# Score stage of a two-layer-type graph network: the pick of one block in 25 moves from a VectorE product to a TensorE mask and a VectorE maximum

## What was changed

VectorE now writes `hi_hot0` as 1 in the 24 wrong blocks and 0 in the right one. `shut16` is a bf16 diagonal of -1e30. In each group a first matmul, `shut16` times that mask broadcast over the two heads (400 columns), starts the bank; the 24 matmuls of the scores add to it. VectorE then takes the maximum over the blocks straight from each bank into `sj_part`, where it multiplied and summed before. The wait of VectorE for `hots_in` goes. `order.settle()` opens each half. The tile of zeros is half as long, and the zeroing matmul of the first stage is bf16.

```diff
             order.step(V.tensor_scalar(ident16[:], iota_row[:], iota_col[:, 0:1], None, ALU.is_equal))
+            order.step(V.tensor_scalar(shut16[:], iota_row[:], iota_col[:, 0:1], -BIG, ALU.is_equal, ALU.mult))
...
-                                    ALU.is_equal).then_inc(hots_made, 1)
+                                    ALU.not_equal).then_inc(hots_made, 1)
...
+                        nc.tensor.matmul(bank(4 + q % LH, P, G * HEADS * NB).rearrange("p (u h b) -> p u h b", u=G, h=HEADS), shut16[:],
+                                         hots_n[q // 2][1][:, q % 2, :].rearrange("p (u b) -> p u b", u=G).unsqueeze(2)
+                                         .to_broadcast([P, G, HEADS, NB]), start=True, stop=True, skip_group_check=True)
                         for u in range(G):
                             for k in range(3):
                                 mm = nc.tensor.matmul(bank(4 + q % LH, P, HEADS * NB, u * HEADS * NB),
                                                       hots_n[q // 2][0][:, q % 2, u * P:(u + 1) * P],
                                                       s_src3[:, k, :, :].rearrange("p h b -> p (h b)"),
-                                                      start=(k == 0), stop=(k == 2))
+                                                      start=False, stop=True, skip_group_check=True)
...
-                with order.loop(NG // LB, 4) as i:
+                with order.loop(NG // LB, 2) as i:
                     for half in range(2):
+                        order.settle()
                         for q in range(half * LH, half * LH + LH):
                             dve.wait_ge(sj_done, l * NG + i * LB + q + 1)
-                            if q % 2 == 0:
-                                dve.wait_ge(hots_in[q // 2], l * (32 * (NG // LB)) + i * 32 + 32)
-                            V.tensor_tensor(
-                                sj_picked[:, q % LH, :, :, :],
-                                bank(4 + q % LH, P, G * HEADS * NB).rearrange("p (u h b) -> p u h b", u=G, h=HEADS),
-                                hots_n[q // 2][1][:, q % 2, :].rearrange("p (u b) -> p u b", u=G).unsqueeze(2)
-                                .to_broadcast([P, G, HEADS, NB]), ALU.mult).then_inc(sj_read, 1)
+                            V.tensor_reduce(sj_part[:, :, (q % LH) * G:(q % LH + 1) * G].rearrange("p h t -> p t h"),
+                                            bank(4 + q % LH, P, G * HEADS * NB).rearrange("p (u h b) -> p u h b", u=G, h=HEADS),
+                                            AX, ALU.max).then_inc(sj_read, 1)
                         dve.wait_ge(sj_read, l * NG + i * LB + half * LH + LH + LB)
-                        order.link(V.tensor_reduce(sj_part[:].rearrange("p h t -> p t h"),
-                                                   sj_picked.rearrange("p q u h b -> p (q u) h b"), AX, ALU.add))
```

More of the change, by code:

```diff
@@ L103 @@
 LH = LB // 2
-PER_LAYER = 138
+PER_LAYER = 112
 FILL_ROWS = SL // P // 16
@@ L175, in build_gnn @@
         ones = sb("ones", [P, P])
-        zeros = sb("zeros", [P, BANK])
+        zeros = sb("zeros", [P, BANK // 2])
         nothing16 = sb("nothing16", [P, P], BF16)
@@ L190, in build_gnn @@
         ident16 = sb("ident16", [P, P], BF16)
+        shut16 = sb("shut16", [P, P], BF16)
         iota_blk = sb("iota_blk", [P, NB])
@@ L905, in zero_acc @@
                 for k in range(NBANK):
-                    mm = nc.tensor.matmul(bank(k, P, PER_BANK * ACC), zeros[:, 0:P], zeros[:, 0:PER_BANK * ACC],
+                    mm = nc.tensor.matmul(bank(k, P, PER_BANK * ACC), nothing16[:], zeros[:].bitcast(BF16)[:, 0:PER_BANK * ACC],
                                           start=True, stop=True)
@@ L1133, in attend @@
                 for k in range(NBANK):
-                    nc.tensor.matmul(bank(k, P, PER_BANK * ACC), nothing16[:], zeros[:, 0:BANK // 2].bitcast(BF16)[:, 0:PER_BANK * ACC],
+                    nc.tensor.matmul(bank(k, P, PER_BANK * ACC), nothing16[:], zeros[:].bitcast(BF16)[:, 0:PER_BANK * ACC],
                                      start=True, stop=True)
```

## What the kernel has to compute

```python
def _gat_layer(x, src_f, dst_f, edge_attr_full, W, b, eW, eb, att):   # called 5 times
    edge_emb = (edge_attr_full @ eW.T + eb).reshape(-1, HEADS, C)
    xt = x @ W
    x_j = xt[src_f].reshape(-1, HEADS, C) + edge_emb
    x_i = xt[dst_f].reshape(-1, HEADS, C)
    alpha = (jnp.concatenate([x_i, x_j], axis=-1) * att[None]).sum(-1)
    alpha = jax.nn.leaky_relu(alpha, NEG_SLOPE)
    amax = jax.ops.segment_max(alpha, dst_f, num_segments=N)[dst_f]
    ex = jnp.exp(alpha - amax)
    denom = jax.ops.segment_sum(ex, dst_f, num_segments=N)[dst_f] + 1e-16
    a = ex / denom
    out = jax.ops.segment_sum(x_j * a[..., None], dst_f, num_segments=N)
    return out.mean(axis=1) + b
```

## The kernel as it stood

| what | value |
|---|---|
| time, median of 3 runs | 7033.22 us (7022.24 to 7033.42) |
| the profiled execution | 7022.86 us, span 7021.0 us |
| PE busy | 5077.5 us (72%) |
| DVE busy | 4494.5 us (64%) |
| POOL busy | 5017.4 us (71%) |
| ACT busy | 1336.0 us (19%) |
| score matmuls, L1089 | x12480, 414.4 us busy |
| score product, L1548 | x520, median 565 ns |
| score sum, L1554 | x130, median 1821 ns |
| gathers of the attention layers, L589 into `ring` | x3320, 3230.3 us busy, 995.6 us idle before them, of it 990.3 us "issue" |

### One profiled run, no edit

How to read it: one execution, slowest core, us unless ns; L and a number is a source line. 1 busy time by engine, 2 the same in 40 slices (tenths; PEclk the granted TensorE clock), 3 DMA queues, 4 the chain that set the end, 5 groups by cost and what they waited for, 6 DMA issues and landing times.

```text
span 7021.0 us, 163348 instructions
## 1 busy us (share of the span) xinstructions
PE 5077.5 (72%) x53982; PEld 4742.8 (68%) x53983; DVE 4494.5 (64%) x11837; ACT 1336.0 (19%) x3098; POOL 5017.4 (71%) x5358
## 2 busy tenths in 40 slices
PE   4655555455444479997689976899967999679996
PEld 3544444344434468996689975799847999568996
DVE  8555555699988785554765556755558555486554
ACT  0000000055444312221022210122111222102221
POOL 0777777477777677776777776777767777677775
PEclk9555555555555589997799986899968999689997
DMA  4222222566666567785668765688746878467885
GB/s 90 63 69 69 72 71 69 137 219 220 205 197 205 188 184 250 250 260 153 189 216 261 249 215 152 191 263 257 242 129 181 259 247 259 137 191 243 256 258 163
DMA packets 829410, 1321.60 MB, mean 188 GB/s; under 512 B 327766, under 2 KB 485808, under 8 KB 827455
## 3 DMA queue, kind: packets, MB, share of 16 engines
q1 hardware_dynamic: 450534, 531.56, 23.7%
q10 hardware_dynamic: 215617, 528.74, 23.2%
q0 software_dynamic: 162656, 253.67, 14.8%
HBM read 1124.10 MB, written 189.31 MB: 187 GB/s over the span
## 4 chain that ended last, share of the span: by engine, by line
POOL 41%; issue 19%; PE 19%; DVE 11%; DMA 8%; DVEq 1%; ACT 0%; SPq 0%; POOLq 0%; ACTq 0%
POOL ring L589 18%; POOL area L589 11%; POOL slots L559 11%; PE ps L951 9%; PE ps L929 5%; DMA onehot<-onehot_dram 4%; DVE sj_part L1554 3%; DVE picked_n L1548 3%; PE ps L1054 1%; DMA hi_hot_n<-hihot_dram 1%; PE ps L967 1%; DVE total_all L1609 1%; PE ps L1075 1%; DMA fill_dram<-empty_fill 1%; PE ps L960 0%
## 5 line engine op out<-in xcount | busy, mean ns | idle before, releaser
L589 POOL DMA_INDIRECT ring<-tab,idx_stage x3320 | 3230.3, 973 | 995.6 <-issue 990.3
L951 PE MATMUL ps<-h_parts,x_masks 128*128 128x192 bf16 x14000 | 1442.9, 251 | 0.0
L929 PE MATMUL ps<-sums_in,onehot 128*128 128x100 f32 x8320 | 1147.2, 286 | 306.1 <-DVE sums_in L1657 181.4
L929 PEld LDWEIGHTS ps<-sums_in,onehot 128*128 128x128 f32 x8320 | 1048.3, 199 | 340.4 <-issue 338.0
L951 PEld LDWEIGHTS ps<-h_parts,x_masks 128*128 128x128 fp8e4 x14000 | 1182.5, 100 | 13.6 <-issue 1.1
L589 POOL DMA_INDIRECT area<-tab,idx_stage x832 | 806.4, 969 | 250.2 <-issue 249.4
L559 POOL DMA_INDIRECT slots<-payload,pos x806 | 797.5, 989 | 234.9 <-issue 223.3
L1638 DVE TENSOR_TENSOR sums_in<-ea_in_sb,ps 128x256 f32<-128x256 f32 x520 | 220.0, 423 | 1145.9 <-PE ps L929 685.0
L1653 DVE TENSOR_TENSOR ps<-ring,ps 128x192 f32<-128x192 f32 (+2 forms) x1880 | 582.4, 310 | 263.9 <-DMA ring<-tab,idx_stage 231.3
L951 PE MATMUL ps<-h_parts,last_mask 128*128 128x192 bf16 x7000 | 726.3, 252 | 0.0
L887 PE MATMUL ps<-nothing 128*128 128x1 bf16 x1407 | 246.0, 175 | 599.6 <-DVE ea_turned L1437 211.9
(11 more groups left out here) (307 smaller groups left out, 6710.3 us busy)
## 6 DMA issues: line engine op xcount, KB each, us to landing
onehot<-onehot_dram SPq DMA_DIRECT2D x520, 512.0 KB
x_masks<-mask_dram ACTq DMA_DIRECT2D x550, 400.0 KB
last_mask<-mask_dram ACTq DMA_DIRECT2D x275, 400.0 KB
mask_dram<-mask_sb ACTq DMA_DIRECT2D x168, 400.0 KB
lo_hot_n<-lohot_dram SPq DMA_DIRECT2D x260, 256.0 KB
onehot_dram<-area ACTq DMA_DIRECT2D x104, 512.0 KB
ring<-tab,idx_stage POOLq DMA_INDIRECT x3320
row_in<-rows_dram SPq DMA_DIRECT2D x75, 704.0 KB
```

The lines of the kernel that those rows point to most:

```text
L589: pool.indirect_dma_start(ring_rows[:, starts[j] + n, :], None, table, bass.IndirectOffsetOnAxis(ap=idx_stage[:, t:t + 1], axis=0),).then_ ...
L929: return nc.tensor.matmul(ps[:].rearrange("p k c -> p (k c)")[:, bass.ds(off, sums_in.shape[1])], onehot, sums_in, start=False, stop=True, ...
L951: mm = nc.tensor.matmul(pe_rows(k), masks_sb[k % MASKS][:, b, :], h_parts[:, :, b, :], start=(b == 0), stop=(b == NB - 1), skip_group_chec ...
```

## Measured

About level: a run takes 0.28% less time than it did.

The changed kernel takes 7013.98 us (median of 9 runs, 7011.55 to 7018.37) against 7034.77 us of the kernel before in the same 9 rounds (7022.24 to 7041.36). The ratio is 0.9972, with a 95% interval of 0.9961 to 0.9982: faster by about 20 us. The profiled execution took 7013.5 us, its span is 7011.6 us.

A forecast was written before the change was run, and what follows sets the result against it. The prediction took GpSimd, with its gathers, to bound the layer alone once its wait for staged indices was nearly gone: 7033 - 29 gives about 7004 us, 8 times in 10 between 6990 and 7030 us.

The forecast's parts named there:

- VectorE sets the pace of the old score stage: Middle of a score stage before the change: VectorE is busy 27.4 of 30 us, and eight groups take 8.90 us.
- Eight groups take 7.4 us in the new stage, limited by DMA: Score stage: DMA rising from 215 to 257 GB/s makes the turn 7.4 us, saving about 15 us a layer.
- the 6.4 us that the prediction worked out for it: Score stage: TensorE's estimated turn of eight groups with the added matmuls at the full clock, 4 x 1.6 us.
- The estimate for VectorE, 5.5 us: Score stage: VectorE's turn of eight groups without its two long sums falls to an estimated 5.5 us.
- Little of it reaches the end: Attention layers: GpSimd gathers without a pause, so the shorter score stage can give back only its 31.5 us of waits.
- 29 us come back: GpSimd's wait for the second quarter's first staged indices, 31.5 us over five layers: some 29 us of it is saved.
- The way to slower, TensorE at its lower clock: Score stage: a turn takes 10.8 us, adding some 120 us, to 7155 us; slower by over 0.2% had chance 0.09.

## Review

### Why the prediction was right, and where its size was off

**The main cause.** GpSimd's gathers bound each attention layer, 664 a layer at about 0.95 us each with 0.30 us between them. The score stage acts on the time almost only through the first gates of a layer's second quarter, where GpSimd waits for VectorE, which works through scores and softmax first, to stage the indices. That wait was 31.5 us over the five layers before and zero after; with it gone, the rest of what the score stages lost (113 us in all) became slack of GpSimd at that gate, 17 to 30 us a layer. Runs show it from both sides. With the third of the three score parts multiplied twice in the changed kernel, which makes the five stages 78 us longer, the kernel took 7011.4 us, no more than the 7014.0 us of the change; with it multiplied three times, 99 us longer still, it took 7081.0 us, and the wait at the gates was 75.4 us.

**VectorE sets the pace of the old score stage: right.** VectorE was busy 27.4 of 30 us. With TensorE's mask matmul added to the old kernel and VectorE's work as it was, the time stayed (ratio 1.0002), so the extra 400 columns a group were free there.

**Eight groups take 7.4 us in the new stage, limited by DMA, where they took 8.90: this term was wrong.** They took 6.72 us. DMA went to 262 GB/s in this stage, above the 257 taken as its bound from the summing loop, where its busy share was only 0.81 (0.87 here). TensorE at the full clock was the limit (busy 29.2 of 30 us), with the 6.4 us that the prediction worked out for it nearly met. The mask matmul took 0.18 us, forecast 0.17. The estimate for VectorE, 5.5 us, was near: it was busy 22.0 us of 30, 4.9 us for eight groups. The stage lost 22.5 us a layer instead of 15. The miss cost the forecast nothing, as what the stage loses beyond the waits becomes slack.

**Little of it reaches the end: right.** The forecast was that only GpSimd's 31.5 us could come back.

**29 us come back: about 20 did; this term was too large.** The median fell by 20.8 us (by the ratio's interval 13 to 27 us). The waits themselves went as forecast; what failed is the step from a wait that vanishes to time gained one for one. An account can be made between a second profile of the old kernel, which lies at its median (span 7031.2 us), and that of the change (7011.6 us). Within the five stretches of gathers (from a layer's first gather to its last) GpSimd's idle time fell by 32.6 us, 31.4 of it the waits at the gates. But its gate instructions, tiny additions that confirm a wait, took 31.2 us instead of 23.5, while the gathers took 3234.5 us instead of 3235.0. The stretches thus fell by 25.4 us. Outside them the changed kernel was 5.8 us longer, 4.4 of it ahead of the first gather. There, executions of one and the same kernel also differ by 6 us, but the four profiles with the new score stage began their gathers 5 us later on average than the four without it (2448.0 against 2443.1 us, the ranges overlap). Whether that part belongs to the change stays open.

The gates are longer where they fall beside VectorE's work in the softmax, which now starts earlier against GpSimd's instructions. The gate below, in the first layer of the changed kernel, is the longest (timeline of DVE and POOL):

```profile
2556.95 3.87 DVE L1582 TENSOR_TENSOR ps<-scores_all,filled 104x2048 f32<-104x2048 f32 x1
2557.74 3.12 POOL L556 TENSOR_TENSOR gate<-gate 128x1 int32<-128x1 int32 x1
```

It took 3.12 us where its kind takes 0.20, and ended with VectorE's long operation, whose two inputs are tiles in SBUF. Five gates of over 1 us occur in the stretches of gathers of the changed kernel, each beside such an operation of VectorE, and none in that profile of the old one (the old kernel with the mask matmul alone had one of 2.90 us). The Trainium skill says on the page "GPSIMD Engine Reference", section Specifications, that GpSimd's SBUF interfaces are shared with VectorE, with contention when a VectorE instruction has two SBUF inputs or runs in a 2-port mode; the rows above agree with it. Gathers that start beside such operations are longer too: 77 took over 1.2 us in the changed kernel and 82 in the old one, so with the five gates 82 instructions were hit in both. Taken together, what these instructions took beyond their usual time was 97.8 us against 93.1, some 5 us more; over all eight profiles it was 92 to 95 us with the old score stage and 94 to 99 with the new. So this accounts for about 5 us of the gap, and no run isolates it.

**The way to slower, TensorE at its lower clock: did not happen.** The granted clock rose from 0.81 to 1.00 in the middle of the stage, and TensorE no longer stopped for up to 2 us in every turn of eight groups. With the mask matmul alone added to the old kernel, stops of 0.8 and 1.3 us stayed, its busy time was 23.1 us of 30 (22.6 before), and the clock was 1.00 there too.

### What to carry to other kernels

When an engine off the shortened stage works without a pause, look for its few waits on that stage: their sum is about the most that the stage can give back, whatever the stage itself loses (here 31 us of waits, of which some 20 came back, where the stages lost 113). A good test is to make the stage longer, not shorter: the time stays flat up to the slack, and the knee shows which wait joins the two paths. A shortened stage also moves what follows it against the other engine's instructions, and part of the gain can go there (here an estimated 5 us, from one pair of profiles).

### What the runs showed of the hardware

- A maximum over 25 values for 16 results straight from PSUM (400 elements a partition) took 0.58 us, the product of the same size 0.57: the sum over 1600 elements in SBUF, 1.82 us, was the part that could be saved.
- A moving operand read with a repeated dimension (the mask for both heads) took 0.18 us for its 400 columns at the full clock, 2.4 GHz. That is no more per column than a plain one: 25 matmuls of 192 columns took 2.22 us.
- GpSimd's indirect DMA instructions differ from their 0.95 us almost only in the softmax stage: 14 to 17 of 664 a layer took over 1.2 us in the kernels before and after, up to 3.6 us, each beside an operation or scan of VectorE with two inputs in SBUF. At most two of them a layer fell at the start of the score stage, and VectorE's products and maxima from PSUM lengthened none.
- Two profiled executions of the same kernel differed by 10 us, with the same waits at the gates (31.5 and 31.4 us). GpSimd's own instructions differed: its 832 gathers ahead of the attention layers took 0.969 us each in one and 0.973 in the other.
